# Cross-attention and feed-forward kernel: other slots for the output and value units, context remainders on VectorE

## The edit

Same work, other places. The output units go from slots 9 and 12 to 11 and 15, the value units from 15, 0, 5, 7 to 0, 5, 7, 8, the next quad's queries from 8 to 9 and its first key unit from 11 to 12. The split of the output weights goes from slot 15 to slot 5 of the next step, that of the key weights from 5 to 6, that of the value weights from 10 to 14. The remainders of the context are taken by VectorE in every batch, at the head of its slots 9 to 12; all other splits stay with GpSimd. SyncE issues its transfers in another order, and since the last output unit stands in slot 15, one more step is unrolled at each end of the loop.

```diff
@@ -57,16 +57,16 @@
 X_STATS, X_MEAN, X_VAR, X_ADD, X_NORM = 0, 1, 3, 4, 4
 
 
-UNITS = {0: ("v", 0, 1), 1: ("q", 0, 1), 3: ("k", 0, 2), 4: ("k", 0, 3), 5: ("v", 0, 2), 7: ("v", 0, 3),
-         8: ("q", 1, 0), 9: ("o", -1, 0), 11: ("k", 1, 0), 12: ("o", -1, 1), 13: ("k", 1, 1), 15: ("v", 1, 0)}
+UNITS = {0: ("v", 0, 0), 1: ("q", 0, 1), 3: ("k", 0, 2), 4: ("k", 0, 3), 5: ("v", 0, 1), 7: ("v", 0, 2),
+         8: ("v", 0, 3), 9: ("q", 1, 0), 11: ("o", -1, 0), 12: ("k", 1, 0), 13: ("k", 1, 1), 15: ("o", -1, 1)}
 X_UNIT = 6
 RING = [UNITS[s] for s in range(SLOTS) if s in UNITS and UNITS[s][0] != "v"]
 PER_QUAD = {"k": 4, "q": 2, "v": 4, "o": 2, "x": 1}
 X_AHEAD = QT + 1
 
-JOBS = {0: [("us", -1, 0)], 2: [("wq", 1, 0)], 3: [("xn", 1, 0)], 4: [("xn", 1, 1)], 5: [("wk", 1, 0)],
-        8: [("us", -1, 1)], 9: [("ctx", 1, 0)], 10: [("ctx", 1, 1), ("wv", 1, 0)], 11: [("ctx", 1, 2)],
-        12: [("ctx", 1, 3)], 15: [("wo", 0, 0)]}
+JOBS = {0: [("us", -1, 0)], 2: [("wq", 1, 0)], 3: [("xn", 1, 0)], 4: [("xn", 1, 1)], 5: [("wo", -1, 0)],
+        6: [("wk", 1, 0)], 8: [("us", -1, 1)], 9: [("ctx", 1, 0)], 10: [("ctx", 1, 1)], 11: [("ctx", 1, 2)],
+        12: [("ctx", 1, 3)], 14: [("wv", 1, 0)]}
 PIECES = {"wo": 1, "wk": 1, "ctx": 4, "wq": 1, "xn": 2, "wv": 1, "us": 2}
 WEIGHTS = ("wq", "wk", "wv", "wo")
 TILES_IN = [("xn", 0), ("xn", 1), ("ctx", 0), ("ctx", 1), ("ctx", 2), ("ctx", 3)]
...
+def by_vector(at, kind):
+
+    return is_first(at) or kind == "ctx"
 
 
 def stand_alone(eng, passed):
...
@@ -136,14 +143,16 @@
 def run_loop(eng, body):
 
     body((-1, QUADS - 1))
-    for q in range(QUADS):
-        body((0, q))
-    with eng.Fori(1, B - 1) as b:
+    for b in range(2):
+        for q in range(QUADS):
+            body((b, q))
+    with eng.Fori(2, B - 1) as b:
         for q in range(QUADS):
             body((b, q))
     for q in range(QUADS):
         body((B - 1, q))
-    body((B, 0))
+    for q in range(2):
+        body((B, q))
 
 
 class Weights:
...
@@ -396,25 +409,27 @@
             def load_weights(at, kind, dn):
                 if not valid(at, dn):
                     return
+                quad = turn(at, dn)
                 if kind == "wq":
                     wait_step(sp, split["wv"], at, 2, 2 * dn)
                 elif kind == "wk":
+                    if isinstance(at[0], int) and step(at) == 0:
+                        wait_step(sp, split["wk"], at, 2, 2)
                     wait_step(sp, split["wo"], at, 2, 2 * dn - 2)
                 elif kind == "wv":
                     wait_step(sp, split["wq"], at, 2, 2 * dn + 2)
+                elif valid(at, 1):
+                    wait_step(sp, split["wk"], at, 2, 2 * dn + 4)
                 else:
-                    if valid(at, 1):
-                        wait_step(sp, split["wk"], at, 2, 4)
-                    else:
-                        wait_step(sp, split["wo"], at, 2, 0)
+                    wait_step(sp, split["wo"], at, 2, 2 * dn)
                 w = {"wq": wq, "wk": wk, "wv": wv, "wo": wo}[kind]
-                sp.dma_start(raw_w[:, WEIGHTS.index(kind) % 2], w[turn(at, dn)]).then_inc(loaded[kind], 16)
+                sp.dma_start(raw_w[:, WEIGHTS.index(kind) % 2], w[quad]).then_inc(loaded[kind], 16)
...
@@ -493,8 +508,21 @@
                 b, q = at
                 for kind, m in TILES_IN[:RAW]:
                     load_tile_in(at, kind, m)
+                load_tile(at)
+                if q == QUADS - 1 and valid(at, 1):
+
+                    wait_batch(sp, bias_ready, at, 2, 2)
+                    stand_alone(sp, passed_sp)
+                    sp.dma_start(mask_raw[:], mask[b + 1:b + 2, :].partition_broadcast(P) if isinstance(b, int)
+                                 else mask[bass.ds(b + 1, 1), :].partition_broadcast(P)).then_inc(mask_loaded, 16)
                 load_weights(at, "wq", 1)
-                load_tile(at)
+                load_weights(at, "wo", -1)
+                if valid(at, 0):
+                    double_queries(at, 0, 1)
+                double_weights(at, "wq")
+                for kind, m in TILES_IN[RAW:2 * RAW]:
+                    load_tile_in(at, kind, m)
+                load_weights(at, "wk", 1)
                 if q == 1:
 
                     if not (isinstance(b, int) and b == 0):
@@ -503,33 +531,19 @@
                         sp.dma_start(y[of_batch(b - 1)].rearrange("o p t d -> p (o t) d"), y_sb[:]).then_inc(y_stored, 16)
                         wait_batch(sp, y_stored, at, 16, 0)
                         stand_alone(sp, passed_sp)
-                    sp.dma_start(y_sb[:], y[of_batch(b)].rearrange("o p t d -> p (o t) d")).then_inc(y_loaded, 16)
-                if q == QUADS - 1 and valid(at, 1):
-
-                    wait_batch(sp, bias_ready, at, 2, 2)
-                    stand_alone(sp, passed_sp)
-                    sp.dma_start(mask_raw[:], mask[b + 1:b + 2, :].partition_broadcast(P) if isinstance(b, int)
-                                 else mask[bass.ds(b + 1, 1), :].partition_broadcast(P)).then_inc(mask_loaded, 16)
-                load_weights(at, "wk", 1)
-                if valid(at, 0):
-                    double_queries(at, 0, 1)
-                double_weights(at, "wq")
-                for kind, m in TILES_IN[RAW:2 * RAW]:
-                    load_tile_in(at, kind, m)
+                    if not isinstance(b, int) or b < B:
+                        sp.dma_start(y_sb[:], y[of_batch(b)].rearrange("o p t d -> p (o t) d")).then_inc(y_loaded, 16)
+                store_tile_of_y(at)
+                double_weights(at, "wk")
+                store_tile_of_xn(at)
                 load_weights(at, "wv", 1)
-                double_weights(at, "wk")
-                store_tile_of_y(at)
-                store_tile_of_xn(at)
-                double_queries(at, 1, 0)
                 for kind, m in TILES_IN[2 * RAW:]:
                     load_tile_in(at, kind, m)
-                load_weights(at, "wo", 0)
+                double_queries(at, 1, 0)
                 double_weights(at, "wv")
 
             sp.dma_start(bout[:], b_out.unsqueeze(0).partition_broadcast(P)).then_inc(bout_in, 16)
             run_loop(sp, body)
-            sp.wait_ge(done["o"], 2 * STEPS)
-            sp.dma_start(y[B - 1], y_sb[:]).then_inc(y_stored, 16)
             sp.wait_ge(y_stored, 16 * B)
             sp.wait_ge(tile_stored, 16 * 3 * STEPS)
...
@@ -592,11 +607,11 @@
                     for kind, dn, m in jobs:
                         before_split(at, kind, dn, m)
                         src, hi, lo = operands((kind, dn, m))
-                        if is_first(at):
+                        if by_vector(at, kind):
                             wait_split(pool, at, kind, dn, 2 * m)
                         stand_alone(pool, passed_pool)
                         pool.tensor_scalar(hi, src, 1.0, 1.0, ALU.mult, ALU.mult).then_inc(split[kind], 1)
-                        if not is_first(at):
+                        if not by_vector(at, kind):
                             wait_split(pool, at, kind, dn, 2 * m + 1)
                             pool.tensor_tensor(lo, src, hi.bitcast(F32), ALU.subtract).then_inc(split[kind], 1)
...
@@ -877,8 +897,8 @@
 
             def body(at):
                 for s in range(SLOTS):
-                    for kind, dn, m in JOBS.get(s, []) if is_first(at) else ():
-                        if has_job(at, kind, dn):
+                    for kind, dn, m in JOBS.get(s, []):
+                        if has_job(at, kind, dn) and by_vector(at, kind):
                             src, hi, lo = operands((kind, dn, m))
                             wait_split(dve, at, kind, dn, 2 * m + 1)
                             dve.tensor_tensor(lo, src, hi.bitcast(F32), ALU.subtract).then_inc(split[kind], 1)
```

More of the change, by code:

```diff
@@ L93, in wait @@
         return
-    assert isinstance(i, int) or per + off > 0
+    assert isinstance(i, int) or 2 * per + off > 0
     eng.wait_ge(sem, per * i + off)
@@ L113, in has_job @@
 def has_job(at, kind, dn):
+    if kind in WEIGHTS:
+        return valid(at, dn)
     return valid(at, dn) and (kind not in ("xn", "ctx") or turn(at, dn) == 0)
@@ L376, in unit_to_evacuate, with of_weight @@
             return kind, dn + (s - 1) // SLOTS, m
+        def of_weight(kind):
+            return {"wq": (wq_hi, wq_lo), "wk": (wk_hi, wk_lo), "wv": (wv_hi, wv_lo), "wo": (wo_hi, wo_lo)}[kind]
         def part(kind, m, k, q):
@@ L416, in double_weights @@
                     return
-                hi, lo = {"wq": (wq_hi, wq_lo), "wk": (wk_hi, wk_lo), "wv": (wv_hi, wv_lo)}[kind]
+                hi, lo = of_weight(kind)
                 wait_step(sp, split[kind], at, 2, 4)
@@ L545, in operands @@
                 return src.rearrange("p (c n) -> p c n", c=DC), xn_hi[:, DC * m:DC * (m + 1)], xn_lo[:, DC * m:DC * (m + 1)]
-            hi, lo = {"wq": (wq_hi, wq_lo), "wk": (wk_hi, wk_lo), "wv": (wv_hi, wv_lo), "wo": (wo_hi, wo_lo)}[kind]
+            hi, lo = of_weight(kind)
```

(20 more changed lines are left out.)

## What the kernel has to compute

```python
def _L0_xattn_ref(x, context, mask, Wq, Wkv, Wout, b_out):
    q = x @ Wq.T
    k, v = jnp.split(context @ Wkv.T, 2, axis=-1)
    # q, k, v -> (B, 16, n, 64)
    sim = jnp.einsum('bhid,bhjd->bhij', q, k) * SCALE
    sim = jnp.where(mask[:, None, None, :], sim, max_neg)
    attn = jax.nn.softmax(sim, axis=-1)
    out = jnp.einsum('bhij,bhjd->bhid', attn, v)
    return out.transpose(0, 2, 1, 3).reshape(B, Nq, HEADS * DIM_HEAD) @ Wout.T + b_out

x = x + _L0_xattn_ref(_layernorm(x), ctx_1024, mask, Wq, Wkv, Wout, b_out)
x = x + _L0_ffn_ref(_layernorm(x), ln1_g, ln1_b, w1, b1, ln2_g, ln2_b, w2, b2)
```

## Baseline

| | |
|---|---|
| median of 3 runs (lowest to highest) | 2137.43 us (2135.79 to 2137.63) |
| profiled execution | 2133.48 us |
| its span | 2131.6 us |
| TensorE matmul busy | 1930.1 us (91%) |
| VectorE busy | 1417.1 us (66%) |
| ScalarE busy | 1390.5 us (65%) |
| GpSimd busy | 1567.7 us (74%) |
| a batch of the attention stage (850 to 1075 us), matmul busy | 211.23 of 225 us, granted clock 0.98 |

### Its profile

How to read it: one execution, slowest core, us unless ns; L and a number is a source line. 1 busy time by engine, 2 the same in 40 slices (tenths; PEclk the granted TensorE clock), 3 DMA queues, 4 the chain that set the end, 5 groups by cost and what they waited for, 6 DMA issues and landing times. The chain is left out here.

```text
span 2131.6 us, 63759 instructions
## 1 busy us (share of the span) xinstructions
PE 1930.1 (91%) x23772; PEld 1437.8 (67%) x23772; DVE 1417.1 (66%) x2924; ACT 1390.5 (65%) x2447; POOL 1567.7 (74%) x1473
## 2 busy tenths in 40 slices
PE   2799989998999899989999899989998999957998
PEld 1677767776777677766777677767776777635887
DVE  4466666665666566665667566657665666637996
ACT  1577767775777577766777677757776777624665
POOL 2577887787777877787778777787778777526886
PEclk7899999999999999999999999999999999987999
DMA  4443333333333433332333333333333333001110
GB/s 136 97 103 77 84 76 97 77 98 70 101 72 86 99 94 78 91 98 54 92 76 96 81 98 78 83 82 98 79 91 93 78 96 73 16 21 40 43 47 30
DMA packets 170084, 169.46 MB, mean 79 GB/s; under 512 B 88055, under 2 KB 110839, under 8 KB 169501
## 3 DMA queue, kind: packets, MB, share of 16 engines
q1 hardware_dynamic: 169708, 165.01, 30.5%
q0 software_dynamic: 48, 0.13, 0.1%
HBM read 63.33 MB, written 17.83 MB: 38 GB/s over the span
## 5 line engine op out<-in xcount | busy, mean ns | idle before, releaser
L620 POOL TENSOR_SCALAR probs<-probs,rinv 128x1024 f32<-128x1024 f32 x512 | 589.7, 1154 | 368.6 <-DVE rinv L915 361.3
L908 DVE CUSTOM_DVE_ANT_0 s_ps<-s_ps,mask_bias 128x1024 f32<-128x1024 f32 x512 | 630.9, 1232 | 280.1 <-PE s_ps L704 270.4
L847 ACT ACTIVATE probs<-s_ps,low 128x1024 f32<-128x1024 f32 x512 | 568.4, 1110 | 1.6 <-DVE low L908 1.6
L719 PE MATMUL m_ps<-pt,v_sb 128*64 128x512 f32 x2048 | 472.2, 603 | 1.1 <-DVE pt L876 0.9
L687 PEld LDWEIGHTS t_ps<-ident,probs 64*128 64x128 f32 x8192 | 318.3, 140 | 163.4 <-issue 163.4
L876 DVE COPY pt<-t_ps 128x512 f32<-128x512 f32 x512 | 350.5, 685 | 107.1 <-PE t_ps L687 93.1
L687 PE MATMUL t_ps<-ident,probs 64*128 64x64 f32 x8192 | 353.7, 226 | 49.8 <-POOL probs L620 31.6
L818 ACT ACTIVATE pt<-t_ps 128x512 f32<-128x512 f32 x512 | 306.1, 598 | 119.9 <-PE m_ps L719 98.7
L719 PEld LDWEIGHTS m_ps<-pt,v_sb 128*64 128x64 f32 x2048 | 136.9, 138 | 265.5 <-issue 264.0
L703 PE MATMUL s_ps<-k_hi,q_hi 64*128 64x512 f32 x512 | 243.5, 476 | 1.7 <-ACT probs L847 1.7
L704 PE MATMUL s_ps<-k_hi,q_hi 64*128 64x512 f32 x512 | 243.6, 476 | 0.0
(11 more groups left out here) (151 smaller groups left out, 4807.5 us busy)
## 6 DMA issues: line engine op xcount, KB each, us to landing
q_hi<-q_hi SPq DMA_DIRECT2D x128, 128.0 KB, 2.3
q_lo<-q_lo SPq DMA_DIRECT2D x128, 128.0 KB, 2.3
raw_w<-in_wq SPq DMA_DIRECT2D x32, 256.0 KB, 4.1
raw_w<-in_wk SPq DMA_DIRECT2D x32, 256.0 KB, 2.8
wq_hi<-wq_hi SPq DMA_DIRECT2D x64, 128.0 KB, 2.3
wq_lo<-wq_lo SPq DMA_DIRECT2D x64, 128.0 KB, 2.3
raw_in<-in_ctxT SPq DMA_DIRECT2D x32, 256.0 KB, 3.9
raw_w<-in_wv SPq DMA_DIRECT2D x32, 256.0 KB, 3.8
```

The costliest lines, as they stand in the source:

```text
L620: pool.tensor_scalar(tile, tile, rinv[:, t:t + 1], 1.0, ALU.mult, ALU.mult).then_inc(normed, 1)
L719: last = pe.matmul(out, now[:, g, 2 * j + r], chunk, start=j == 0, stop=j == QT - 1)
L847: act.activation(probs[:, t % (2 * QT)], s_ps[:, t % 2], ACT.Exp, bias=low[:, t:t + 1], scale=-1.0, accum_out=rowsum[:, t:t + 1]).then_inc ...
L908: dve.tensor_tensor_reduce(out=tile, in0=tile, in1=bias, scale=1.0, scalar=LARGEST, op0=ALU.add, op1=ALU.min, accum_out=low[:, s:s + 1]).t ...
```

## Measured

Slower: a run takes 3.3% more time than it did.

The changed kernel takes 2205.81 us, median of 4 runs (2201.74 to 2210.29), against 2136.61 us for the kernel before in the same comparison: ratio 1.0328, 95% interval 1.0297 to 1.0359, 69 us slower. The prediction was 2139 us. The profiled execution has a span of 2208.0 us (2131.6 before), 76.4 us more.

A forecast was written before the change was run, and what follows sets the result against it. TensorE was taken to bound the kernel, with only waits it takes itself to be won back. Terms -9 (u wait), +7 (context remainders) and +4 (prologue) summed to about +2: 2139 us, range 2105 to 2164.

The forecast's parts named there:

- The copy frees the transposes' bank, so TensorE waits in these slots.: Slots 9 to 12: VectorE's copy stands behind the context remainder, so TensorE waits 8 to 9 us a batch.
- a chain of 8 to 9 us a batch: Slots 9 to 12: TensorE's summed wait on VectorE and GpSimd working in turn; net about +1 a batch, +7 us.
- wait for the remainder 4.1: Second key unit, once a batch: TensorE's wait for the last context remainder, 4.1 us, counted as removed.
- low clock 3: After the second key unit's wait: granted clock at 0.50, priced at about 3 us a batch, counted as removed.
- wait for u 1: First output unit: wait for the low part of u, 1 us a batch counted as removed in the chain's sum.
- four rounds of 4.7 us: Slots 9 to 12: rounding, remainder, copy, mask with readout, reciprocal and normalization in turn, 4.7 us a round.
- The new value unit in slot 0 should find its doubled weights.: Slot 0: the value unit should not wait for its doubled weights; the weights' splits only change places.
- The wait for u mostly moves: From the first output unit to slot 10's transposes, which need GpSimd's normalization; 0.3 us kept in 31 steps, -9 us.
- I had taken 0.9, from slot 2: Slot 10's transposes: wait for GpSimd's normalization behind the split of u, judged by slot 2's 0.9 us a time.
- Prologue: +4 us: Prologue: key weights loaded later add some 4 us.
- The rival "small stalls that also lower the clock": Slower case: small stalls that also lower the clock give about 2160 us; slower as a whole had chance 0.42.

The follow-up runs named there:

- the first edit: Changed kernel with VectorE's context remainders moved from the head to the end of its slots 9 to 12: 2172.02 us, ratio 1.0169.
- the kernel with both edits: Changed kernel with context remainders at the end of VectorE's slots, and value weights split in slot 10 and loaded ahead of the key weights: 2147.42 us, ratio 1.0042.

## Review

### Why the prediction was wrong

The forecast was 2139 us; the kernel took 2205.8. The main cause of the loss: VectorE took the context remainders at the head of its slots, ahead of the copy that frees the transposes' PSUM bank. With only that moved to the end of the slot, the kernel went from 2205.8 to 2172.0 us; with the remainders back on GpSimd, to 2179.0; and with the remainders at the head of the slot as the sole edit of the kernel before, that one went from 2137.7 to 2161.3. The second cause: value weights split in slot 14 and used in slot 0, with their load moved to just ahead of the context's. Splitting and loading them earlier gave 2190.8 us alone and, with the first edit, 2147.4: together 58 of the 69 us.

By stretches of the profiled execution, what was forecast against what was measured ("last steps" are the fourth steps of batches 0 to 6, in which the next batch's context is split):

| stretch | forecast, us | measured |
|---|---|---|
| last steps, slots 9 to 14 | +7 | +25.2 |
| ordinary steps and slots 0 to 8 of the last steps | -9 | +29.9 |
| last steps, slot 15 (the loop's end) | nothing | +13.6 |
| prologue and step 0 | +4 | +6.5 |
| tail | nothing | +1.2 |

- *"The copy frees the transposes' bank, so TensorE waits in these slots."* Right. The wait of the transposes for VectorE's copy was 34.1 us in the changed kernel (5.5 before), 5.9 with the remainder at the slot's end and 7.0 with it on GpSimd. In the kernel before with only the remainders moved the hold was the same and the victim another: once a batch value products waited 4.6 us for an addition that stood behind a remainder on VectorE.
- *The size of it: a chain of 8 to 9 us a batch, against 8.1 won (wait for the remainder 4.1, low clock 3, wait for u 1); +1 a batch, +7 in all.* Wrong; it is 3.6 us a batch, 25 in all (+69.8 us in slots 9 to 12 of seven steps, -44.6 in slots 13 and 14). Slots 9 to 12, in which the wait for u had also stood, were to grow by 7 to 8 us a batch and grew by 10.0; slots 13 and 14 were to give back 7.1 and gave 6.4. That the chain came so near was partly luck: the forecast's four rounds of 4.7 us make 18.8, and the four slots at its own 2.7 and 4.9 us make 13.0, which is 6 and not 8 to 9. What the rounds lack is in the trace: in slot 9 the copy waits until GpSimd is through the split of u and a normalization (TensorE idle 3.8 us), and in five batches the second key unit still waits 2.3 us for the last remainder. I also let the low clock vanish from my sum with the old wait, though the new waits bring it: in 975 to 985 us the granted clock was 0.71 and 0.61.
- *"The new value unit in slot 0 should find its doubled weights."* This step failed outright and had been put at nothing; the edit that undoes it was worth 15 us alone and 25 with the remainders at the slot's end. I counted the distance from the split (slot 14) to the use in slots, and not on the clock with the transfers between. In the trace the split ended at 938.6 us, the doubling transfers were issued from 938.7 to 941.0 (2.2 to 3.6 us each from issue to landing), and the value unit, which was ready for them 1.29 us earlier, started at 944.2. In the kernel before, 11 to 17 us lay between the last issue and the use in every step but the first; in the changed one 2.5 to 4.4 us, and some 10 where the loop's end lies between.
- *How that time divides* was not the wait alone. The wait of 20.8 us went, and the transposes' wait for GpSimd's normalizations grew by 21.6 in its place; slots 0 and 1 of all steps got only 7.6 us shorter, and 5.0 with the remainders at the slot's end. The rest came at the loop's end (5.3 and 5.5 us) and, with the remainders at the slot's end, in slots 9 to 12 (9.0), where GpSimd then waited 10 us for context tiles in place of 25.4. Split and load were moved together, so no run tells them apart.
- *The wait for u mostly moves; 0.3 us kept in each of 31 steps, -9 us.* The mechanism was right, the remainder kept was not. The wait of 38.4 us for the low part of u fell to 4.4, while that of the transposes for GpSimd's normalizations rose from 31.6 to 51.4 us, and to 86.9 in the kernel with both edits. At slot 10 TensorE waits 1.3 us where the output unit had waited 1.07. I had taken 0.9, from slot 2, though GpSimd now also splits the key weights two slots ahead of it: in one ordinary step it is busy with hardly a break from that split (856.4 us) to the normalization TensorE waits for (865.1 us). And slot 2 itself rose from 0.9 to 1.2 us where the value unit no longer waits. Nothing was kept: the ordinary steps of the kernel with both edits are 18.5 us longer than before, 0.8 us each, 12.3 of it in slots 0 and 1 and 5.2 in slots 9 and 10.
- *Prologue: +4 us.* The right kind; 6.5 us with step 0.
- *The loop's end* was not in the prediction: slot 15 of the last steps costs 13.6 us more, and 8 in both kernels that split and load the value weights early. An extra unrolled batch alone made no difference (2135.0 against 2137.7 us), and with SyncE's branch 12 us early TensorE still stood idle 5.1 us there. What remains is that TensorE's instructions come late (rows released by "issue": 12.6 us at five places before, 25.3 in eight pieces after); why they come later with the new program is open.

The range ended at 2164 us. The rival "small stalls that also lower the clock", priced at 2160 us, was right in kind, but the time is 46 us beyond it: it had no term for the weights or the loop's end, and a gain on u that was a loss.

Left open: the last 11 us are the net of 18.5 in the ordinary steps, 8.1 at the loop's end, 5.1 in prologue and step 0 and 19.2 won in slots 9 to 14 of the last steps. Which part of the new order of units and transfers brings each was not isolated by a run.

### What to carry to other kernels

A short job on an engine with room is not free when it stands at the head of an in-order slot and waits for another engine: what counts is what stands behind it. Here four jobs of 0.7 us a batch held back a copy and what follows it, and cost 34 us in all; at the slot's end they did not. When a split or load moves later, write down the time from its end to its use together with the transfers between, as times in the trace and not as slots; and when a job moves, look whether its load was moved too (the split put back without its load cost a further 129 us), and what the load now stands ahead of. A wait that ends with a job of a loaded engine does not vanish when the waiting unit moves: ask what that engine does next and who needs it. For the same reason the length of a wait is not what its removal is worth: 20.8 us of it went here, and 21.6 came back as the next one.

### What the runs showed that was not expected

- In the changed kernel three waits of TensorE of 3.8, 1.4 and 2.3 us within 20 us were followed by two stretches at clock 0.50, of 6.8 and 3.4 us; in the kernel before, one wait of 3.6 us by one stretch of 6.8. Over the whole span the mean granted clock is 0.952 instead of 0.969, 212 us at 0.50 instead of 132.
- After the loop's branch TensorE stands idle 6.3 us in the changed kernel, in two pieces, the second after nine of sixteen transposes; before it was one piece of 2.5 us.
